# Taking ready and natural tiles in turn in the last two layers of a four-layer graph network

## The chip, the cores and the metric

The kernel runs on one core of a Trainium2 chip. The metric is the device time of one execution in microseconds (us). Of a core's engines, TensorE (PE in the rows, its weight loads PEld) multiplies and transposes, VectorE (DVE) and ScalarE (ACT) do elementwise work, GpSimd (POOL) small arithmetic on columns, and SyncE (SP) issues the transfers.

## The reference

Four layers on 4096 nodes with 128 features, each `x = x + layer(relu(layernorm(x)))`, all over the same dense 4096 x 4096 matrix `adj` in fp32. Layers 2 and 3 are those of the change:

```
# layer 2: normalized graph convolution
adj_hat = adj + I;  d = (rowsum(adj_hat) + 1e-8) ** -0.5
out2 = relu(((d[:, None] * adj_hat * d[None, :]) @ h) @ weight)
# layer 3: hyperbolic graph convolution
h3 = h_add(h_mul(h, embed), embed_bias)            # norms, tanh, arctanh, dot products per row
neigh = exp_map_zero(adj @ log_map_zero(h3))
out3 = h_add(h_mul(concat(h, neigh), layer), layer_bias)
```

Layer 0 is a normalized convolution too, layer 1 graph attention. The numbers in the text count layers from 0.

## The kernel before

**Tiles.** A layer's rows are cut into 8 blocks of 512, a block's 4096 columns into 4 quarters of 1024, and a quarter into 8 tiles of 128 columns. The product of a block, `adj[block] @ features`, is built up transposed in one PSUM bank (`OT`, 128 x 512), tile by tile, and needs each tile of `adj` transposed. fp32 values are split into a high and a low part (`hi`, `lo`) that TensorE multiplies in fp32r: three matmuls of 128 x 512 a tile (L571 to L573: hi x hi, lo x hi, hi x lo).

**Natural and ready tiles.** Most quarters are loaded from `adj` as they are ("natural"): four transposes of 128 x 128 write a tile to one of 4 PSUM buffers `TP` (L549), ScalarE copies it to `hi` (L846), VectorE subtracts to get `lo` (L1148). Ten of the 32 quarters were transposed in layer 0 and stored in DRAM (`at_scratch`, the list `STORED0`). In layers 2 and 3 they are loaded "ready": no transposes, and `hi` and `lo` read the quarter in SBUF directly. The stored quarters are (block, quarter): (0,0), (0,2), (1,1), (2,1), (2,3), (3,2), (4,2), (4,3), (5,3), (6,3); block 7 has none.

**The order.** `WORK` is the list of the 512 tiles of layers 2 and 3, and n is the place in it. At step n TensorE does `turn(n)` (if natural) and then `product(n - 3)` (LAG = 3), ScalarE `split_hi(n)`, VectorE `split_lo(n)`. In layer 3 the first six quarters of blocks 0 and 1 come in a row, then quarter 3 of both. `hi` and `lo` have 4 buffers. Quarters go into a ring of 4 slots in the order of `SEQ`; SyncE issues the load of quarter q + 4 when q has been turned (natural) or split (ready).

**The small work behind a block.** When a block's products end, its sums go through a chain of small steps, each pinned to a step number counted from `BASE[g]`, the end of the block ("post step"); it runs beside the next block's tiles. For layer 2: product with the weight (PE L588, post step 5), scaling and residual on VectorE (7, 8), layernorm (9 to 16, its last result is `hw`, L1064; it needs `rs`, a power that GpSimd computes), transposes of it (PE L597, step 18) and the embedding product (L603, step 20), squares (17, 18, 23, 24, ScalarE), dot products (24, 25, VectorE), logarithms and tanh on ScalarE at the steps LOGS2 = 21, TANH2 = 28, the coefficients `al` and `be` from GpSimd, applied on VectorE at MOBIUS2 = 33 to 35 (L1227, L1230, L1234), squares again, and a late logarithm (ScalarE at LOGS2B = 40, GpSimd's result `sc`) that VectorE needs at LATE2 = 45 (L1240). A block is 32 steps, so post steps 33 to 48 fall beside the first half of the block after the next, together with that block's predecessor's layernorm. GpSimd takes `rs` of block s only after the late logarithm of block s - 1. Layer 3's chain is shorter and starts every 28 steps: first norm `nth`, tanh, logarithm, `sc`, W3 to W3 + 2 on VectorE, a second `nth`, `be`, MOBIUS3. The step numbers follow from durations in us divided by an assumed time of a step, PACE2 = 1.1 and PACE3 = 1.05.

Of the kernel before, what the change touches and what calls it, by code (L numbers as in the profile page):

```python
# [37 lines left out]
AT_LAG = 2  # L38
# [24 lines left out]
for _o in range(BLOCKS):  # L63
    POST0.append(max(RUN_START[BELOW + _o + 1] - RUN_START[BELOW] + LAG + 4, POST0[-1] + POST0_STEPS if POST0 else 0))

STORED0 = [(0, 0), (0, 2), (6, 3), (5, 3), (4, 2), (4, 3), (3, 2), (2, 1), (2, 3), (1, 1)]
STORED2 = []
KEPT0 = [r >= BELOW and (b, j // QT) in STORED0 for r, (b, j1, j2) in enumerate(RUNS) for j in range(j1, j2)]
KEPT0_BEFORE = list(itertools.accumulate((int(k) for k in KEPT0), initial=0))
SEQ = ([(1, s, c) for s in range(BLOCKS) for c in range(QUARTERS)]  # L70
       + [(2, s, c) for s in range(2) for c in range(QUARTERS - 1)] + [(2, s, QUARTERS - 1) for s in range(2)]
       + [(2, s, c) for s in range(2, BLOCKS) for c in range(QUARTERS)])


# [48 lines left out]
def build(nc, x_d, adj_d, w0_d, b0_d, in2_d, w1_d, w2_d, b2_d, w3_d, b3_d, wg2_d, emb_d, lay_d, eb_d, lb_d, out_d):  # L123
    ctx = ExitStack()
    with ctx:
# [217 lines left out]
        STORED_AFTER = []
        for q, (p, s, c) in enumerate(SEQ):
            uses[q % QUARTERS] += 2 if p == 1 and (s, c) in STORED2 else 0
            STORED_AFTER.append(uses[q % QUARTERS])

        def slot_of0(k):
# [67 lines left out]
        def _(sp):  # L416
# [92 lines left out]
        def _(pe):  # L509
# [29 lines left out]
            def turn(n):  # L539
                _, _, j, q, _ = WORK[n]  # L540
                i, m = j % QT, NATURAL_BEFORE[n]
                if i == 0:
                    pe.wait_ge(adj_in[q % QUARTERS], 16 * IN_AFTER[q])
                if m >= BUFS:
                    before = NATURAL_BEFORE.index(m - BUFS + 1) - 1
                    if KEPT[before]:
                        pe.wait_ge(at_kept, KEPT0_BEFORE[-1] + KEPT_BEFORE[before] + 1)
                for r in range(R4):
                    mm = pe.transpose(TP[m % BUFS][:, r * P:(r + 1) * P],  # L549
                                      quarter[q % QUARTERS][:, r, i * P:(i + 1) * P], idf[:, :])  # L550
                mm.then_inc(turned, 1)

            def product(n):
                p, s, j, _, _ = WORK[n]
                e = s % 2
                y_hi, y_lo = FEATURES[p]
                if s == 0 and j % R4 == 0:
                    pe.wait_ge(y_ready, p * BLOCKS + j // R4 + 1)
                if j == 0:
# [5 lines left out]
                if p == 1 and j == TILES - 1:  # L565
# [154 lines left out]
        def _(act):  # L720
# [127 lines left out]

            def keep_at(n):

                act.wait_ge(lo_done, STEPS + n + 1)
                act.activation(unit_of(n), TP[NATURAL_BEFORE[n] % BUFS][:, :].rearrange("p (r m) -> p r m", r=R4),
                               ACT.Copy).then_inc(at_kept, 1)

            def store_at(n):

                _, s, j, q, _ = WORK[n]
                cols = slice((j % QT - 3) * P, (j % QT + 1) * P)
                act.wait_ge(at_kept, KEPT0_BEFORE[-1] + KEPT_BEFORE[n + 1])
                act.dma_start(at_d[s, j // QT, :, :, cols], quarter[q % QUARTERS][:, :, cols])\  # L860
                   .then_inc(at_stored[q % QUARTERS], 16)

            def take_sums(p, s, e):
# [85 lines left out]
            def gcn_passes():  # L949
                for n in range(len(WORK) + POST_STEPS):  # L950
                    if n < len(WORK):
                        split_hi(n)
                    if 0 <= n - AT_LAG < len(WORK) and KEPT[n - AT_LAG]:
                        keep_at(n - AT_LAG)
                    m = n - AT_LAG - 1
                    if 0 <= m < len(WORK) and KEPT[m] and WORK[m][2] % R4 == R4 - 1:
                        store_at(m)
                    for g in range(2 * BLOCKS):
# [582 lines left out]
```

## Time and profile before

| | |
|---|---|
| runs | 1489.52, 1490.99, 1492.05 us; median 1490.99 |
| the profiled execution | 1488.5 us, its span 1486.7 us |
| granted TensorE clock, mean | 0.962 of full |
| TensorE matmul, weight load busy | 1299.8, 1097.6 us |
| VectorE, ScalarE, GpSimd busy | 1173.1, 1061.9, 381.2 us |
| HBM read, written | 313.13, 23.07 MB |
| layers 2 and 3 | from about 853 to 1453 us, and a tail without tiles to the end |

The span is the time from the first to the last instruction; the time of an execution has 1.8 us more around it. Busy times of an engine say how much it did, not that it was the limit: what it waited for, and who waited for it, stands in other views.

### The profile page before, as it was taken

The numbers are of one execution on the slowest core, as the hardware profiler recorded it, in microseconds if no ns is written. First come the engines' busy times: TensorE is split into PE (matmuls) and PEld (weight loads), VectorE is DVE, ScalarE is ACT, GpSimd is POOL, SyncE is SP. The second block draws the span as 40 slices with busy tenths as digits, with TensorE's granted clock in tenths as the row PEclk, the third lists the DMA queues.
The fourth block names the chain that finished last, engine by engine and source line by source line (L and its number), as shares of the span: only waits on it lengthen the run. The fifth ranks groups of instructions, "written<-read, shape, count | busy, mean of one in ns | idle before, by whom it ended". The sixth has DMA issues, their size and how long they took to land.

```text
span 1486.7 us, 22889 instructions
## 1 busy us (share of the span) xinstructions
PE 1299.8 (87%) x8326; PEld 1097.6 (74%) x8326; DVE 1173.1 (79%) x1993; ACT 1061.9 (71%) x1916; POOL 381.2 (26%) x887
## 2 busy tenths in 40 slices
PE   5377998999948998899899899999999999999991
PEld 3256776888838988888888888677778777777781
DVE  3879996688789999999999477677777776777772
ACT  3457777677658998899888557667666767776672
POOL 0101002000000101110110103655555534555445
PEclk9779999999968999999999999999999999999996
DMA  9999975788835444444444566565565575566630
GB/s 330 391 374 361 360 292 203 306 324 331 336 144 179 161 171 170 170 170 170 162 149 171 200 227 226 212 221 198 220 226 204 201 268 219 197 254 237 234 100 14
DMA packets 80144, 337.66 MB, mean 227 GB/s; under 512 B 3616, under 2 KB 12960, under 8 KB 73376
## 3 DMA queue, kind: packets, MB, share of 16 engines
q1 hardware_dynamic: 68752, 315.11, 57.0%
q10 hardware_dynamic: 11280, 21.11, 3.8%
q8 instruction: 65, 1.06, 0.3%
q14 instruction: 47, 0.39, 0.1%
HBM read 313.13 MB, written 23.07 MB: 226 GB/s over the span
## 4 chain that ended last, share of the span: by engine, by line
PE 41%; DVE 33%; POOL 12%; DMA 4%; issue 3%; ACT 3%; SPq 3%; POOLq 0%; ACTq 0%
PE TP L549 7%; PE TP L637 6%; POOL ps L1423 5%; DVE ring L1310 5%; DVE ring L1300 5%; PE OT L571 5%; DVE R L1306 4%; PE OT L573 4%; PE OT L572 4%; PE OT L660 3%; DMA ring<-in_adj_dram 3%; PE OT L661 3%; PE OT L662 3%; DVE lo L1148 3%; DVE e_beside L1310 2%
## 5 line engine op out<-in xcount | busy, mean ns | idle before, releaser
L698 PE MATMUL OT<-H,ET 128*128 128x128 f32 x2048 | 284.8, 283 | 41.2 <-ACT ET L976 39.9
L1148 DVE TENSOR_TENSOR lo<-TP,hi 128x512 fp32r<-128x512 f32 x352 | 238.7, 687 | 101.7 <-ACT hi L846 99.5
L698 PEld LDWEIGHTS OT<-H,ET 128*128 128x128 f32 x2048 | 250.7, 193 | 66.0 <-ACT ET L976 62.1
L846 ACT ACTIVATE hi<-TP 128x512 fp32r<-128x512 f32 x352 | 205.5, 595 | 127.5 <-PE TP L549 126.3
L1101 DVE TENSOR_TENSOR lo<-TP,hi 128x512 fp32r<-128x512 f32 x256 | 172.3, 687 | 66.1 <-ACT hi L776 63.7
L776 ACT ACTIVATE hi<-TP 128x512 fp32r<-128x512 f32 x256 | 151.6, 597 | 101.4 <-PE TP L637 92.1
L549 PE MATMUL TP<-idf,ring 128*128 128x128 f32 x1408 | 210.5, 272 | 0.0
L549 PEld LDWEIGHTS TP<-idf,ring 128*128 128x128 f32 x1408 | 174.9, 140 | 46.3
L637 PE MATMUL TP<-idf,ring 128*128 128x128 f32 x1024 | 158.5, 279 | 21.8 <-DMA ring<-in_adj_dram 21.8
L637 PEld LDWEIGHTS TP<-idf,ring 128*128 128x128 f32 x1024 | 131.8, 145 | 60.0 <-DMA ring<-in_adj_dram 16.6
L976 ACT ACTIVATE ET<-TP 128x512 f32<-128x512 f32 x256 | 143.1, 628 | 12.4 <-PE TP L683 12.4
L660 PE MATMUL OT<-hi,YA_hi 128*128 128x512 f32 x256 | 125.1, 489 | 29.6 <-DVE lo L1101 11.7
L1148 DVE TENSOR_TENSOR lo<-ring,hi 128x512 fp32r<-128x512 f32 x160 | 106.0, 687 | 50.4 <-ACT hi L846 49.8
L571 PE MATMUL OT<-hi,YB_hi 128*128 128x512 f32 x256 | 118.9, 464 | 13.0 <-DVE lo L1148 12.9
L571 PE MATMUL OT<-hi,YA_hi 128*128 128x512 f32 x256 | 119.5, 467 | 6.9 <-DVE lo L1148 5.4
L1381 POOL TENSOR_TENSOR ps<-ve,nhalf 128x4 f32<-128x4 f32 x8 | 24.1, 3012 | 394.8 <-DVE ve L1048 394.8
L846 ACT ACTIVATE hi<-ring 128x512 fp32r<-128x512 f32 x160 | 94.8, 624 | 14.9 <-PE OT L573 11.0
L661 PE MATMUL OT<-lo,YA_hi 128*128 128x512 f32 x256 | 104.2, 407 | 0.0
L662 PE MATMUL OT<-hi,YA_lo 128*128 128x512 f32 x256 | 103.8, 406 | 0.0
L572 PE MATMUL OT<-lo,YA_hi 128*128 128x512 f32 x256 | 101.4, 396 | 0.0
L573 PE MATMUL OT<-hi,YA_lo 128*128 128x512 f32 x256 | 101.2, 395 | 0.0
L573 PE MATMUL OT<-hi,YB_lo 128*128 128x512 f32 x256 | 101.0, 395 | 0.0
(181 smaller groups left out, 2688.5 us busy)
## 6 DMA issues: line engine op xcount, KB each, us to landing
ring<-in_adj_dram SPq DMA_DIRECT2D x124, 2048.0 KB, 7.9
ring<-at_scratch SPq DMA_DIRECT2D x20, 2048.0 KB, 7.9
at_scratch<-ring ACTq DMA_DIRECT2D x20, 1024.0 KB, 7.7
ring<-in_adj_dram SPq DMA_DIRECT2D x4, 1024.0 KB, 7.6
H<-in_L_gnn_inlayer_dram SPq DMA_DIRECT2D x2, 1024.0 KB, 8.2
e_beside<-in_L_gnn_inlayer_dram SPq DMA_DIRECT2D x2, 1024.0 KB, 13.6
out_dram<-X SPq DMA_DIRECT2D x8, 256.0 KB, 6.5
W<-in_L_gnn_W_dram ACTq DMA_DIRECT2D x1, 128.0 KB, 4.0
```

The costliest lines, as they stand in the source:

```text
L549: mm = pe.transpose(TP[m % BUFS][:, r * P:(r + 1) * P], quarter[q % QUARTERS][:, r, i * P:(i + 1) * P], idf[:, :])
L571: pe.matmul(OT[e][:, :], y_hi[:, j, :], a_hi, start=(j == 0), stop=False)
L572: pe.matmul(OT[e][:, :], y_hi[:, j, :], a_lo, start=False, stop=False)
L573: pe.matmul(OT[e][:, :], y_lo[:, j, :], a_hi, start=False, stop=(j == TILES - 1)).then_inc(spent, 1)
L637: mm = pe.transpose(TP[k % BUFS][:, i * P:(i + 1) * P], quarter[slot][:, i, (j % QT) * P:(j % QT + 1) * P], idf[:, :])
L660: pe.matmul(OT[r % 2][:, :], y_hi[:, j, :], a_hi, start=(j == j1), stop=False)
L661: pe.matmul(OT[r % 2][:, :], y_hi[:, j, :], a_lo, start=False, stop=False)
L698: mm = pe.matmul(OT[i // R4][:, r * P:(r + 1) * P], ET[:, g % BUFS, k, :], H[:, g * R4 + k, :], start=(g == 0 and k == 0), stop=(g == GROU ...
L776: act.activation(hi[:, k % BUFS, :], TP[k % BUFS][:, :], ACT.Copy).then_inc(hi_done, 1)
L846: act.activation(hi[:, n % BUFS, :].rearrange("p (r m) -> p r m", r=R4), src, ACT.Copy)\
L1101: dve.tensor_tensor(lo[:, k % BUFS, :], TP[k % BUFS][:, :], hi[:, k % BUFS, :].bitcast(F32), ALU.subtract).then_inc(lo_done, 1)
L1148: dve.tensor_tensor(lo[:, n % BUFS, :].rearrange("p (r m) -> p r m", r=R4), src, hi[:, n % BUFS, :].bitcast(F32).rearrange("p (r m) -> p r ...
```

## The change

Where a block has both ready and natural quarters, they are taken in pairs of one ready and one natural quarter, and the tiles of a pair alternate: ready, natural, ready, natural. Quarters without a partner follow whole. Block 0, 2 and 4 (two ready quarters each) alternate throughout, blocks 1, 3, 5 and 6 in their first 16 steps; block 7 is as it was. In layer 3 the six quarters at the start form three pairs. What the products of a block are, and how many, stays the same; `start` and `stop` of the sums go by the first and the last tile of a block instead of by column. A ring slot is given back at the last tile of its quarter (`LAST_IN`), so the two slots of a pair are given back together. The paces become 1.08 and 0.98; of the post steps this moves three, all in layer 3: W3 from 20 to 21, TANH3B from 28 to 29, MOBIUS3 from 33 to 34. Code for storing further quarters in layer 2, whose list was empty, is gone; it issued no instructions.

```diff
-SEQ = ([(1, s, c) for s in range(BLOCKS) for c in range(QUARTERS)]
-       + [(2, s, c) for s in range(2) for c in range(QUARTERS - 1)] + [(2, s, QUARTERS - 1) for s in range(2)]
-       + [(2, s, c) for s in range(2, BLOCKS) for c in range(QUARTERS)])
-WORK = [(p, s, QT * c + i, q, is_natural(p, s, c)) for q, (p, s, c) in enumerate(SEQ) for i in range(QT)]
-LAST_OF = {(p, s): n for n, (p, s, _, _, _) in enumerate(WORK)}
+def grouped(p, quarters):
+
+    ready = [c for c in quarters if c[1:] in STORED0]
+    others = [c for c in quarters if c[1:] not in STORED0]
+    pairs = min(len(ready), len(others))
+    return ([[ready[i], others[i]] for i in range(pairs)] + [[c] for c in ready[pairs:]] + [[c] for c in others[pairs:]])
+
+
+def of_blocks(p, blocks, columns):
+
+    return [(p, s, c) for s in blocks for c in columns]
+
+
+TURNS = [g for s in range(BLOCKS) for g in grouped(1, of_blocks(1, [s], range(QUARTERS)))]
+TURNS += grouped(2, of_blocks(2, range(2), range(QUARTERS - 1))) + grouped(2, of_blocks(2, range(2), [QUARTERS - 1]))
+TURNS += [g for s in range(2, BLOCKS) for g in grouped(2, of_blocks(2, [s], range(QUARTERS)))]
+SEQ = [q for g in TURNS for q in g]
+WORK = [(p, s, QT * c + i, SEQ.index((p, s, c)), is_natural(s, c)) for g in TURNS for i in range(QT) for p, s, c in g]
+FIRST_OF, LAST_OF, LAST_IN = {}, {}, {}
+for _n, (_p, _s, _, _q, _) in enumerate(WORK):
+    FIRST_OF.setdefault((_p, _s), _n)
+    LAST_OF[(_p, _s)] = LAST_IN[_q] = _n
+FEATURES_NEEDED = list(itertools.accumulate((p * BLOCKS + j // R4 + 1 for p, _, j, _, _ in WORK), max))
...
-PACE2, PACE3 = 1.1, 1.05
+PACE2, PACE3 = 1.08, 0.98
...
             def slot_free(q):
 
-                p, s, c = SEQ[q]
-                if p == 1 and (s, c) in STORED2:
-                    sp.wait_ge(at_stored[q % QUARTERS], 16 * STORED_AFTER[q])
-                elif is_natural(p, s, c):
-                    sp.wait_ge(turned, STEPS + NATURAL_BEFORE[(q + 1) * QT])
-                else:
-                    sp.wait_ge(lo_done, STEPS + (q + 1) * QT)
+                if WORK[LAST_IN[q]][4]:
+                    sp.wait_ge(turned, STEPS + NATURAL_BEFORE[LAST_IN[q] + 1])
+                else:
+                    sp.wait_ge(lo_done, STEPS + LAST_IN[q] + 1)
...
-                if s == 0 and j % R4 == 0:
-                    pe.wait_ge(y_ready, p * BLOCKS + j // R4 + 1)
-                if j == 0:
+                if n == 0 or FEATURES_NEEDED[n] > FEATURES_NEEDED[n - 1]:
+                    pe.wait_ge(y_ready, FEATURES_NEEDED[n])
+                if n == FIRST_OF[(p, s)]:
```

The instructions on TensorE in layer 2's block 1, which is ready in quarter 1. Before, in front of that quarter and in it:

```order
L549 MATMUL TP<-idf,ring 128x128 x4
L571 MATMUL OT<-hi,YA_hi 128x512
L572 MATMUL OT<-lo,YA_hi 128x512
L573 MATMUL OT<-hi,YA_lo 128x512
L571 MATMUL OT<-hi,YA_hi 128x512
L572 MATMUL OT<-lo,YA_hi 128x512
L573 MATMUL OT<-hi,YA_lo 128x512
L571 MATMUL OT<-hi,YA_hi 128x512
L572 MATMUL OT<-lo,YA_hi 128x512
L573 MATMUL OT<-hi,YA_lo 128x512
```

The same engine in the same block of the change, in its first half (its lines stand 5 further down):

```order
L554 MATMUL TP<-idf,ring 128x128 x4
L576 MATMUL OT<-hi,YA_hi 128x512
L577 MATMUL OT<-lo,YA_hi 128x512
L578 MATMUL OT<-hi,YA_lo 128x512
L576 MATMUL OT<-hi,YA_hi 128x512
L577 MATMUL OT<-lo,YA_hi 128x512
L578 MATMUL OT<-hi,YA_lo 128x512
L554 MATMUL TP<-idf,ring 128x128 x4
L576 MATMUL OT<-hi,YA_hi 128x512
L577 MATMUL OT<-lo,YA_hi 128x512
```

The four transposes stood in front of every product or of none for eight products; now they stand in front of every second.

The instructions on VectorE in layer 2's block 6, first half, from the residual (`X<-yw,X`, post step 8 of block 5) to the product with the late logarithm's result (`tw<-hv,sc`, post step 45 of block 4). Before:

```order
L1202 TENSOR_TENSOR X<-yw,X 128x512
L1148 TENSOR_TENSOR lo<-TP,hi 128x512
L1037 BN_STATS st<-X 128x6 x2
L1148 TENSOR_TENSOR lo<-TP,hi 128x512
L1037 BN_STATS st<-X 128x6 x2
L1148 TENSOR_TENSOR lo<-TP,hi 128x512
L1045 BN_AGGR mv<-st 128x2 x4
L1048 TENSOR_SCALAR ve<-mv 128x4
L1148 TENSOR_TENSOR lo<-TP,hi 128x512 x2
L1240 TENSOR_TENSOR tw<-hv,sc 128x512
```

The same place of the change (its lines stand 14 further up):

```order
L1188 TENSOR_TENSOR X<-yw,X 128x512
L1134 TENSOR_TENSOR lo<-TP,hi 128x512
L1023 BN_STATS st<-X 128x6 x2
L1134 TENSOR_TENSOR lo<-ring,hi 128x512
L1023 BN_STATS st<-X 128x6 x2
L1134 TENSOR_TENSOR lo<-TP,hi 128x512
L1031 BN_AGGR mv<-st 128x2 x4
L1034 TENSOR_SCALAR ve<-mv 128x4
L1134 TENSOR_TENSOR lo<-ring,hi 128x512
L1134 TENSOR_TENSOR lo<-TP,hi 128x512
L1226 TENSOR_TENSOR tw<-hv,sc 128x512
```

Every second split beside the late logarithm now reads the ring in SBUF instead of PSUM; the small operations between them are the same ones at the same steps.

## Rows read from the trace of the kernel before

**Rows 1.** Busy time by engine in a stretch: layer 3, products 312 to 480.

```profile
core 0: us, PE busy (x) PEld busy (x) DVE busy (x) ACT busy (x) POOL busy (x), PEclk, DMA share, GB/s
1224.90:1417.30 192.40, 182.09 (x1002) 146.82 (x1001) 136.69 (x254) 137.17 (x313) 98.94 (x251) 1.00 0.60 225
```

**Rows 2.** Timeline of TensorE: first matmuls of products, ready run, then natural.

```profile
870.31 0.39 PE L571 MATMUL OT<-hi,YA_hi 128*128 128x512 f32 x1
...
871.00 0.40 PE L571 MATMUL OT<-hi,YA_hi 128*128 128x512 f32 x1
...
873.90 0.48 PE L571 MATMUL OT<-hi,YA_hi 128*128 128x512 f32 x1
...
875.04 0.48 PE L571 MATMUL OT<-hi,YA_hi 128*128 128x512 f32 x1
...
877.32 0.48 PE L571 MATMUL OT<-hi,YA_hi 128*128 128x512 f32 x1
```

**Rows 3.** Waits from 853 us on: waiting engine and line, releaser, us, times, longest.

```profile
PEld OT L571 <- DVE lo L1148: 42.1, 66, 1.9
...
PE OT L571 <- DVE lo L1148: 18.3, 34, 1.7
...
DVE tw L1240 <- POOL sc L1423: 1.0, 2, 0.7
```

**Rows 4.** Timeline: one natural tile, transposes, `hi`, `lo`.

```profile
873.55 0.60 PE L549 MATMUL TP<-idf,ring 128*128 128x128 f32 x4
...
874.18 0.60 ACT L846 ACTIVATE hi<-TP 128x512 fp32r<-128x512 f32 x1 [0.54 <-PE TP L549]
...
874.81 0.69 DVE L1148 TENSOR_TENSOR lo<-TP,hi 128x512 fp32r<-128x512 f32 x1 [0.45 <-ACT hi L846]
```

**Rows 5.** Timeline of VectorE: one loop of layer 2's small work, blocks 5 and 6.

```profile
1060.86 0.41 DVE L1064 TENSOR_SCALAR hw<-yw 128x512 f32<-128x512 f32 x1
...
1082.95 0.69 DVE L1227 TENSOR_TENSOR hv<-pq,al 128x512 f32<-128x512 f32 x1 [3.01 <-POOL be L1423]
...
1100.28 0.41 DVE L1064 TENSOR_SCALAR hw<-yw 128x512 f32<-128x512 f32 x1
```

**Rows 6.** Line 1064, all eight `hw`: duration ns, first and last start.

```profile
L1064 DVE TENSOR_SCALAR hw<-yw x8: 412/415/423, 902.1 to 1178.3; 128x512 f32<-128x512 f32 x8
```

**Rows 7.** GpSimd in four stretches: late logarithm beside ready, natural; mix beside natural, ready.

```profile
928.79:938.95 10.16, 8.61 (x19) 1.00 0.56 208
1087.99:1095.67 7.68, 6.14 (x19) 1.00 0.72 273
994.44:1002.65 8.21, 6.61 (x19) 1.00 0.83 311
1112.63:1122.30 9.67, 8.14 (x19) 1.00 0.60 225
```

**Rows 8.** Timeline: block 2's `be`, one instruction of its late logarithm, its `hw`.

```profile
923.53 0.20 POOL L1423 TENSOR_TENSOR be<-ps 128x4 f32<-128x4 f32 x1
...
932.23 0.71 POOL L1423 TENSOR_TENSOR ps<-ps 128x4 f32<-128x4 f32 x1
...
943.47 0.42 DVE L1064 TENSOR_SCALAR hw<-yw 128x512 f32<-128x512 f32 x1
```

**Rows 9.** Timeline of GpSimd in layer 3: first `nth` and `be` of groups.

```profile
1295.43 0.20 POOL L1423 TENSOR_TENSOR be<-ps 128x4 f32<-128x4 f32 x1
...
1297.95 0.32 POOL L1427 TENSOR_SCALAR nth<-nth 128x4 f32<-128x4 f32 x1
...
1395.78 0.24 POOL L1427 TENSOR_SCALAR nth<-nth 128x4 f32<-128x4 f32 x1
...
1422.07 0.20 POOL L1423 TENSOR_TENSOR be<-ps 128x4 f32<-128x4 f32 x1
...
1460.13 0.24 POOL L1427 TENSOR_SCALAR nth<-nth 128x4 f32<-128x4 f32 x1
...
1480.97 0.20 POOL L1423 TENSOR_TENSOR be<-ps 128x4 f32<-128x4 f32 x1
```

**Rows 10.** Loads of ready quarters, line 499: time from issue to landing.

```profile
DMA to landing us min/median/max: 7.6/7.9/12.4
```

More of the change, by code:

```diff
@@ L66, with is_natural @@
 STORED0 = [(0, 0), (0, 2), (6, 3), (5, 3), (4, 2), (4, 3), (3, 2), (2, 1), (2, 3), (1, 1)]
-STORED2 = []
 KEPT0 = [r >= BELOW and (b, j // QT) in STORED0 for r, (b, j1, j2) in enumerate(RUNS) for j in range(j1, j2)]
 KEPT0_BEFORE = list(itertools.accumulate((int(k) for k in KEPT0), initial=0))
-SEQ = ([(1, s, c) for s in range(BLOCKS) for c in range(QUARTERS)]
-       + [(2, s, c) for s in range(2) for c in range(QUARTERS - 1)] + [(2, s, QUARTERS - 1) for s in range(2)]
-       + [(2, s, c) for s in range(2, BLOCKS) for c in range(QUARTERS)])
-def is_natural(p, s, c):
-    return (s, c) not in STORED0 and not (p == 2 and (s, c) in STORED2)
-WORK = [(p, s, QT * c + i, q, is_natural(p, s, c)) for q, (p, s, c) in enumerate(SEQ) for i in range(QT)]
-NATURAL_BEFORE = list(itertools.accumulate((int(u[4]) for u in WORK), initial=0))
-KEPT = [p == 1 and (s, j // QT) in STORED2 for p, s, j, _, _ in WORK]
-KEPT_BEFORE = list(itertools.accumulate((int(k) for k in KEPT), initial=0))
-LAST_OF = {(p, s): n for n, (p, s, _, _, _) in enumerate(WORK)}
+def grouped(p, quarters):
[9 more added lines that the diff above has]
+SEQ = [q for g in TURNS for q in g]
+def is_natural(s, c):
+    return (s, c) not in STORED0
+WORK = [(p, s, QT * c + i, SEQ.index((p, s, c)), is_natural(s, c)) for g in TURNS for i in range(QT) for p, s, c in g]
+NATURAL_BEFORE = list(itertools.accumulate((int(u[4]) for u in WORK), initial=0))
+FIRST_OF, LAST_OF, LAST_IN = {}, {}, {}
[3 more added lines that the diff above has]
+FEATURES_NEEDED = list(itertools.accumulate((p * BLOCKS + j // R4 + 1 for p, _, j, _, _ in WORK), max))
 BASE = []
@@ L342, in build @@
             STORED0_AFTER.append(uses[n % QUARTERS])
[L343 to L346, printed above, removed]
         def slot_of0(k):
@@ L494, in _ @@
                     slot_free(q - QUARTERS)
-                if is_natural(p, s, c):
+                if is_natural(s, c):
                     sp.dma_start(quarter[q % QUARTERS], adj_d[s * ROWS:(s + 1) * ROWS, c * QCOLS:(c + 1) * QCOLS]
@@ L543, in turn @@
                     pe.wait_ge(adj_in[q % QUARTERS], 16 * IN_AFTER[q])
[L544 to L547, printed above, removed]
                 for r in range(R4):
@@ L564, in product @@
                 pe.wait_ge(lo_done, STEPS + n + 1)
-                if p == 1 and j == TILES - 1:
+                if p == 1 and n == LAST_OF[(p, s)]:
                     for r in range(R4):
@@ L570, in product @@
                 a_hi, a_lo = hi[:, n % BUFS, :], lo[:, n % BUFS, :]
-                pe.matmul(OT[e][:, :], y_hi[:, j, :], a_hi, start=(j == 0), stop=False)
+                pe.matmul(OT[e][:, :], y_hi[:, j, :], a_hi, start=(n == FIRST_OF[(p, s)]), stop=False)
                 pe.matmul(OT[e][:, :], y_hi[:, j, :], a_lo, start=False, stop=False)
-                pe.matmul(OT[e][:, :], y_lo[:, j, :], a_hi, start=False, stop=(j == TILES - 1)).then_inc(spent, 1)
+                pe.matmul(OT[e][:, :], y_lo[:, j, :], a_hi, start=False, stop=(n == LAST_OF[(p, s)])).then_inc(spent, 1)
             def weigh(p, s, e):
@@ L847, in split_hi @@
                    .then_inc(hi_done, 1)
[L849 to L861, printed above, removed]
             def take_sums(p, s, e):
@@ L952, in gcn_passes @@
                         split_hi(n)
[L953 to L957, printed above, removed]
                     for g in range(2 * BLOCKS):
```

## The prediction

> **What bounds the kernel now.** The change touches layers 2 and 3 alone, so I first cut the trace into stretches. The stretch of layer 3's steady part, products 312 to 480, took 192.40 us at a granted clock of 1.00, with TensorE busy for 182.09 of them (the busy time of pipelined matmuls, so not proof that it is full) and the DMA engines for 0.60 [rows 1]. Next, the steps in order of time, TensorE alone. In a run of ready tiles two products start 0.69 to 0.70 us apart; in a run of natural tiles, with four transposes in front of each product, 1.14 us [rows 2]. A transposed tile thus costs 0.44 us more. In the two layers 352 tiles are natural and 160 ready (the counts of L1148 by form, and of the kernel's table), which makes 352 x 1.14 + 160 x 0.70 = 513 us. The two layers took about 600 (from 853 to 1453 us). I put the small products that follow each block (idr, weigh, turn_h, embed_h) at about 45, an estimate from the 0.9 to 1.7 us by which a product with such work in front starts later. The waits list bears out the rest: TensorE's weight load stood waiting for VectorE's `lo` 42.1 us in 66 places, and the matmul behind it 18.3 in 34, partly in the same gaps [rows 3]. **So no order of tiles can give back more than about 42 us**, as the number of products and transposes does not change.
>
> Why does `lo` come late? Three things compete. (a) The split chain of one tile: transposes at 873.55, `hi` to 874.78, `lo` to 875.50, product at 877.32 [rows 2, 4]; a natural run has 1.8 us to spare. In an alternating run the product follows the transposes by three products and one other turn, 3 x 0.70 + 0.44 + 0.35 = 2.9 us after their start (0.35 from 873.55 to 873.90), against 1.95 needed: 0.9 us to spare. (b) VectorE's own load: its extra operations at post steps 7 to 16. (c) The chain of one block's small work, which runs over VectorE, ScalarE and GpSimd and is tied to the next block's: `hw` ended a loop at 1060.86 and at 1100.28, 39.4 us [rows 5], and the eight `hw` run from 902.1 to 1178.3, 39.5 us each on average [rows 6], although a block with one ready quarter needs only 24 x 1.14 + 8 x 0.70 + 4.0 = 37.0 us of TensorE and one with two 33.5. That the loops hardly differ says that this chain, not TensorE, sets layer 2's pace.
>
> **The chain and the ready tiles.** I compared the same 19 GpSimd instructions in two places each. The late logarithm took 10.16 us beside ready tiles and 7.68 beside natural ones; the mix 9.67 beside ready and 8.21 beside natural [rows 7]. So ready splits (both inputs in SBUF) hold GpSimd up: by 2.48 us over about 6 of them, 0.41 each, and by 1.46 over 6 of them in the mix. The Trainium skill (GPSIMD Engine Reference, section 1, Specifications) says that GpSimd's SBUF interfaces are shared with VectorE and contend with its instructions that have two SBUF inputs; this case's trace agrees, 2.48 us in the late logarithm. Read to the letter it lets every one of the ready splits in such a stretch hold GpSimd, whether or not one of its instructions is starting; the sum would then be that of rival D below instead of mine.
>
> **The change, part by part.**
>
> *Layer 2, first half of a block* (from `be` to the next `hw`, post steps 33 to 48). Today a block such as 6 is natural here and takes from 1082.95 to 1100.28, 17.3 us; block 2, whose quarters 1 and 3 are ready, took from 923.73 to 943.47, 19.7 [rows 5, 8]. The change moves the ready quarter of blocks 3, 5 and 6 from the second half to here, and blocks 2 and 4 alternate throughout, as do the first 48 steps of layer 3: six such halves. In an alternating half only about 4 ready splits meet the late logarithm, 4 x 0.41 = 1.7, so 17.3 + 1.7 = 19.0 us (bounds 17.3 and 19.7). TensorE needs only 16 x 0.92 + 1.4 = 16.1 there, so its time is not what counts.
>
> *Layer 2, second half* (from `hw` to `be`). It took 22.1 us in blocks with quarter 3 ready [rows 5]. Natural, the mix loses its 1.46 us: 20.6; TensorE's own need is 15 x 1.14 + 2.6 = 19.7, so it fits. Loop: 19.0 + 20.6 = 39.6 against 39.4, so **+0.2 for each of six loops, +1.2**. Between the `hw` of blocks 6 and 7 now stand 32 natural tiles in a row: 32 x 1.14 + 4.0 = 40.5, **+1.1**. Block 1's ready tiles meet only the first block's normalization, whose operations a pure run has no room for and an alternating one has: **-1**, an estimate. Layer 2 with the first 48 steps of layer 3: **about +1.5** (from -9, were the holding nil and only TensorE's 37.0 counted, to +6, with 19.7 and a full loss).
>
> *Layer 3, products 312 to 480.* Today's floor is 56 x 0.70 + 112 x 1.14 + 6 x 1.7 = 177.1 us, so 15.3 of the 192.4 are waits [rows 1]. They come where post work meets a pure ready run (VectorE has 0.69 us of split in steps of 0.70). The load is lighter here: a group's chain from `nth` to `be` took 26.3 us beside natural tiles and 20.8 with no splits at all [rows 9], and from `be` to the next `nth` 2.5 [rows 9]. Its least length lies between; I take 24 (the middle, since the steps that space the work out are shorter in an alternating run), add 8 held instructions of 0.41 and the 2.5, and have 29.8 us for a group in alternating tiles, where TensorE needs 28 x 0.92 + 1.7 = 27.5. Four of six groups are mostly so; the other two have 16 natural tiles and TensorE's 31.0. With 0.8 us of local waits each: 4 x 29.8 + 2 x 31.0 + 4.8 = 186 us, **-6** (bounds -12 and 0). W3, TANH3B and MOBIUS3 one step later (PACE3 0.98) cost nothing: the step is covered by the next group's tiles, and after the last tile no split stands between.
>
> *The ring.* Two quarters are now given back together and two loads wait for the pair behind them, 16 steps = 14.7 us and 1.4 to 2.6 of small products. The longest time of such a load, in a pair issued together, was 12.4 us, and twice the median is 15.8 [rows 10]. I take 0. The cover is one pair of tiles: without it each of some six places would cost 1 us.
>
> Sum: 1488.5 (the profiled execution; its span of 1486.7 and 1.8 around it) + 1.5 - 6 = **1484.0**. The profiled execution stood 2.5 under the median of the runs shown, 1490.99, so I predict **1486.5**. Less than 0.2%, 3 us, is about what a measurement of this kernel can't tell from no change.
>
> **The rivals.**
> B, *the waits vanish*: alternating evens VectorE's load, 0.69 in 0.92 us on average, and the chain follows. For it: `lo` waits are TensorE's only large ones. Against it: the loops of 39.4 us whatever the tiles. It would give layer 2's -9 and layer 3's -9: 1470.5 as profiled, 1473.
> C, *nothing comes of it*: as many waits as now, at other places, 1491 +- 3. For it: both halves of the loop trade the same 1.5 us.
> D, *slower*: every ready split beside a running chain holds GpSimd, 0.41 for 8 instead of 4 in each late logarithm, 1.7 x 6 = +10, and layer 3 gains nothing: 1488.5 + 1.5 + 10 - 3 = 1497 as profiled, 1499.5. (-3: `hw` waits hide part.) It decides from the point at which a held instruction costs some 0.6 us instead of 0.41, since 24 + 32 of them then eat the 4.5 of the forecast. For it: single instructions of 0.20 that took 0.71 in block 2's stretch [rows 8].
> E, *the loads come late*: 6 x 1 to 2 us, 1492 to 1498; the 12.4 us speak against it, and I count it with D.
>
> **How the numbers follow.** Forecast 0.45, B 0.15, C 0.18, D with E 0.22. The forecast's own range is 1481 to 1490; toward B and D the range goes to 1475 and 1497. Faster by over 0.2%: most of the forecast (0.38) and B, 0.53. Within: the rest of it and C less a little, 0.22. Slower: 0.25.
>
> **What would show it.** The mean distance of two `hw` stays near 39.5 us in layer 2 (37 or less: B). From `be` to `hw` 19 us in blocks 3 to 6, from `hw` to `be` 20 to 21. The late logarithm near 9.3 us in place of 7.7. Products 312 to 480 in about 186 us. VectorE idle for GpSimd's `sc` (L1240 of before) for 1 to 2 us in each block, where today it is 1.0 in all [rows 3]. Loads land before their first use. I am wrong if the late logarithm stays at 7.7 us, or if layer 3's groups take 31 us or more.

## The result, and the profile after

The changed kernel takes **1484.51 us** (median of 5 runs, 1483.88 to 1484.89), the kernel before on the same chip 1490.94 (5 runs, 1489.52 to 1492.05). The ratio is 0.9959, with a 95% interval of 0.9944 to 0.9973: 0.4% faster. The forecast was 1486.5 in a range of 1475 to 1497. The profiled execution took 1484.3 us with a span of 1482.5, before 1488.5 with 1486.7.

To see where the 4.2 us of the spans are, the two layers are cut at the same products in both kernels (n counts their tiles; a stretch begins with the product of its first n). First the kernel after, busy time by engine in five stretches: n = 0 to 48, 48 to 256, 256 to 304, 312 to 480, and 480 to the last. After the stretch stands its length.

```profile
core 0: us, PE busy (x) PEld busy (x) DVE busy (x) ACT busy (x) POOL busy (x), PEclk, DMA share, GB/s
856.17:903.67 47.50, 47.44 (x268) 39.25 (x269) 40.06 (x85) 30.81 (x57) 2.52 (x3) 1.00 0.53 199
903.67:1161.58 257.91, 245.56 (x1411) 199.18 (x1410) 187.56 (x411) 173.41 (x429) 141.94 (x386) 1.00 0.58 221
1161.58:1218.11 56.53, 51.51 (x272) 40.58 (x270) 41.77 (x86) 38.24 (x93) 30.72 (x77) 0.97 0.46 173
1227.17:1413.14 185.97, 182.09 (x1004) 146.90 (x1002) 135.24 (x254) 136.68 (x312) 102.44 (x250) 1.00 0.63 245
1413.14:1448.84 35.70, 35.70 (x216) 29.95 (x215) 24.81 (x45) 23.76 (x55) 16.87 (x51) 1.00 0.24 74
```

The same of the kernel before for the first three; the fourth is [rows 1], and the fifth took 35.65.

```profile
853.96:903.78 49.82, 49.40 (x277) 40.02 (x277) 40.07 (x85) 30.67 (x55) 2.52 (x3) 1.00 0.60 220
903.78:1160.27 256.49, 246.79 (x1403) 198.20 (x1402) 185.73 (x410) 173.77 (x431) 141.55 (x384) 1.00 0.58 215
1160.27:1215.78 55.51, 50.99 (x278) 40.16 (x276) 42.95 (x87) 38.38 (x93) 28.08 (x80) 1.00 0.63 233
```

The reader is to see one large difference: layer 3's steady part, 192.47 to 185.97 us with the same starts in both, **-6.5**. TensorE did the same work there (182.09 us busy in both), so only waits went. Layer 2's first block with its neighbour gained 2.3, its other blocks lost 1.4, and the passage to layer 3 lost 1.0. With the short stretch n = 304 to 312 (9.07, now 9.06) the two layers went from 599.0 to 592.7, -6.3. In the spans that is partly hidden, because the unchanged layers 0 and 1 ended 2.2 us later in this profile (n = 0 at 856.17 instead of 853.96). That is scatter: the changed kernels below, which have those layers unchanged too, come to n = 0 between 854 and 858.

In the waits from 853 us on, the ones that answer to [rows 3] (waiting engine, tile and line, releaser; us in all, times, longest us):

```profile
PEld OT L576 <- DVE lo L1134: 31.8, 53, 2.3
...
PE OT L576 <- DVE lo L1134: 14.3, 30, 2.1
```

TensorE's weight load waits for `lo` 31.8 us instead of 42.1, and the matmul behind it 14.3 instead of 18.3. These are the waits that left. GpSimd's own busy time did not fall: 141.55 us before and 141.94 after in the second stretch, 98.94 [rows 1] and 102.44 in the fourth. So the change did not free GpSimd, and in layer 2 the loop of the chain stayed as long as it was. Line 1050 is now `hw` (duration ns, first and last start):

```profile
L1050 DVE TENSOR_SCALAR hw<-yw x8: 416/420/423, 901.7 to 1179.3; 128x512 f32<-128x512 f32 x8
```

Seven loops in 277.6 us are 39.7 each, where before they were 39.5 [rows 6]. One of them, block 4's second and block 5's first half, both alternating, in the timeline of VectorE (start, duration; in brackets the wait ahead of it):

```profile
1020.82 0.42 DVE L1050 TENSOR_SCALAR hw<-yw 128x512 f32<-128x512 f32 x1
...
1042.47 0.69 DVE L1213 TENSOR_TENSOR hv<-pq,al 128x512 f32<-128x512 f32 x1 [3.01 <-POOL be L1409]
...
1055.97 0.69 DVE L1226 TENSOR_TENSOR tw<-hv,sc 128x512 f32<-128x512 f32 x1 [0.60 <-POOL sc L1409]
...
1060.50 0.42 DVE L1050 TENSOR_SCALAR hw<-yw 128x512 f32<-128x512 f32 x1
```

From `hw` to the step that takes `be` it is 21.7 us and from there to the next `hw` 18.0, where before a loop had 22.1 and 17.3 [rows 5]: the ready tiles' cost moved from one half into both. The wait of 3.01 us for `be` stands there as before. The late logarithm of that loop on GpSimd, the same 19 instructions as in [rows 7]:

```profile
1007.64:1016.27 8.63, 7.12 (x19) 1.00 0.00 0
```

It took 8.63 us beside alternating tiles (natural 7.68, ready 10.16 [rows 7]).

### The profile page after: what moved, and what is told of

It reads as the page before. It is cut to its first block, busy times and chain, and to the rows that moved or that the text cites. A ratio compares the mean times of both kernels' runs of the same rounds, so it can differ in the third digit from the quotient of the medians.

```text
span 1482.5 us, 22886 instructions
## 1 busy us (share of the span) xinstructions
PE 1305.4 (88%) x8326; PEld 1106.2 (75%) x8326; DVE 1173.0 (79%) x1993; ACT 1062.3 (72%) x1916; POOL 387.8 (26%) x887
## 4 chain that ended last, share of the span: by engine, by line
PE 39%; DVE 33%; POOL 13%; DMA 5%; ACT 4%; issue 4%; SPq 3%; POOLq 0%; ACTq 0%
PE TP L554 6%; PE TP L642 6%; POOL ps L1409 6%; DVE ring L1296 5%; DVE ring L1286 5%; PE OT L576 4%; DVE R L1292 4%; PE OT L578 4%; DMA ring<-in_adj_dram 4%; PE OT L577 4%; PE OT L665 3%; PE OT L666 3%; PE OT L667 3%; DVE e_beside L1296 3%; DVE e_beside L1286 2%
## 5 line engine op out<-in xcount | busy, mean ns | idle before, releaser
L642 PE MATMUL TP<-idf,ring 128*128 128x128 f32 x1024 | 160.8, 282 | 21.7 <-DMA ring<-in_adj_dram 21.7
L642 PEld LDWEIGHTS TP<-idf,ring 128*128 128x128 f32 x1024 | 133.7, 146 | 60.6 <-DMA ring<-in_adj_dram 17.3
L1134 DVE TENSOR_TENSOR lo<-ring,hi 128x512 fp32r<-128x512 f32 x160 | 110.0, 687 | 41.9 <-ACT hi L851 40.9
L851 ACT ACTIVATE hi<-ring 128x512 fp32r<-128x512 f32 x160 | 100.3, 627 | 11.1 <-PE OT L578 4.0
## 6 DMA issues: line engine op xcount, KB each, us to landing
e_beside<-in_L_gnn_inlayer_dram SPq DMA_DIRECT2D x2, 1024.0 KB, 12.8
```

The lines of the kernel that those rows point to most:

```text
L642: mm = pe.transpose(TP[k % BUFS][:, i * P:(i + 1) * P], quarter[slot][:, i, (j % QT) * P:(j % QT + 1) * P], idf[:, :])
L851: act.activation(hi[:, n % BUFS, :].rearrange("p (r m) -> p r m", r=R4), src, ACT.Copy)\
L1134: dve.tensor_tensor(lo[:, n % BUFS, :].rearrange("p (r m) -> p r m", r=R4), src, hi[:, n % BUFS, :].bitcast(F32).rearrange("p (r m) -> p r ...
```

## The experiments

Two theories stood against each other. **Held GpSimd**: a split with both inputs in SBUF holds GpSimd up, the chain of small work over GpSimd sets layer 2's loops, so alternating only spreads the cost there, while layer 3, whose chain is shorter, gains from the evener load. **VectorE's load**: the pure ready run fills VectorE (0.69 of each 0.70 us), and the slower GpSimd is a side effect of no weight. A third question was how much of the gain the paces give without any turn. The stretch times below are those of n = 0 to 48, 48 to 256, 256 to 304 and 312 to 480; before: 49.8, 256.5, 55.5, 192.5; after: 47.5, 257.9, 56.5, 186.0.

### Layer 3 alone, layer 2 alone

```diff
 def grouped(p, quarters):
+    if p == 1:
+        return [[c] for c in quarters]
```

> Layer 2 in the order of before, layer 3 in turn, paces of the change. My theory (layer 2's loops are set by the chain of small work, so turns give nothing there; all of the gain is layer 3's): 1484 to 1486 us, 5 to 7 us under before; layer 2's eight hw 39.4 to 39.5 us apart. Rival 1 (both layers gain, layer 2 about half): 1487 to 1489. Rival 2 (the paces gave it): also 1484 to 1486, but then the paces alone do as well.

Measured 1487.19 us, ratio 0.9976 (0.9966 to 0.9986); stretches 49.8, 257.2, 56.6, 186.1. Busy time of the fourth:

```profile
1230.38:1416.45 186.07, 182.18 (x1003) 146.92 (x1002) 135.22 (x254) 136.71 (x312) 102.69 (x250) 1.00 0.63 245
```

The other half of the change, with `p == 2` in that condition and the old paces:

> Layer 2 in turn, layer 3 in the order of before, paces of before. My theory: 1490 to 1492 us, no change; hw 39.7 us apart. Rival 1 (layer 2 gives half): 1487 to 1488, hw 39.0 or less.

Measured 1488.28, ratio 0.9988 (0.9979 to 0.9996); stretches 47.5, 257.2, 55.5, 192.5.

```profile
1224.17:1416.66 192.49, 182.22 (x1004) 146.89 (x1002) 136.78 (x254) 137.21 (x313) 98.42 (x251) 1.00 0.60 225
```

So the 6.5 us of layer 3 come from layer 3's own edit (186.07 with it, 192.49 without), and the 2.3 of the first stretch from layer 2's. The medians add up: -3.6 and -2.5 against the kernel before of that batch, 1490.76, make -6.1; the whole change had -6.4. Both expectations missed in the same point: layer 2's order was to give nothing, and it gives 2.5 us. Note that n = 48 to 256 took 257.2 in the first of the two, where nothing in it was changed: 0.7 us is scatter in that stretch, and half of the change's +1.4 could be that.

### The turn without the paces, the paces without the turn

```diff
-PACE2, PACE3 = 1.08, 0.98
+PACE2, PACE3 = 1.1, 1.05
```

> The change with the paces of before: in layer 3 W3 at step 20, TANH3B at 28, MOBIUS3 at 33. My theory: the three steps are covered by other tiles, so 1484 to 1486 us; VectorE may wait up to 0.9 us longer for sc in groups of alternating tiles (TensorE's spare covers it). Rival 2 (the later steps took the waits for GpSimd away): 1487 to 1490.

Measured 1487.94, ratio 0.9984 (0.9975 to 0.9993); stretches 47.5, 259.0, 56.6, 188.9. The second puts the new paces into the kernel before:

> The kernel before with the paces of the change, nothing else. My theory: 1490 to 1492 us, unchanged; W3 one step later takes up to 1 us off two of the waits of before. Rival 2: 1485 to 1487.

Measured 1488.33, ratio 0.9986 (0.9977 to 0.9995); stretches 49.8, 256.4, 56.5, 189.8. The fourth stretch of each, old paces with the turn and then new paces without it:

```profile
1229.52:1418.39 188.87, 184.10 (x1004) 147.73 (x1002) 135.76 (x254) 137.45 (x313) 100.92 (x254) 0.99 0.62 241
```

```profile
1227.35:1417.17 189.82, 181.49 (x1004) 146.91 (x1001) 136.12 (x254) 136.42 (x312) 101.16 (x250) 1.00 0.61 227
```

Layer 3's 6.5 us are two gains that add: the turn gives 3.6 to 3.8 (192.5 to 188.9; 189.8 to 186.0) and the three moved steps 2.7 to 2.9 (192.5 to 189.8; 188.9 to 186.0). The prediction and both expectations here had put the second at nothing. The kernel with the old paces also had TensorE's granted clock down twice, for a few us each: to a mean of 0.68 between 942.34 and 947.34 us, which goes with its longer second stretch (259.0), and to 0.54 between 1254.50 and 1257.86, in the fourth. At product 347 it stood 1.0 us behind the change, and the other 1.9 us came later, at a granted clock of 1.00. Without the turn no such drop lies in the fourth stretch of either kernel, so the 2.7 is the cleaner number.

Where does the gain of the steps show? VectorE takes its instructions in order, so while one waits at the head, the splits behind it wait too. W3's first step is `hv` behind `sc`, kernel after:

```profile
DVE hv L1238 <- POOL sc L1409: 2.4, 3, 1.6
```

and with the old paces:

```profile
DVE hv L1238 <- POOL sc L1409: 5.7, 3, 2.7
```

One step earlier, VectorE reaches that instruction longer before GpSimd's result is there. The wait at MOBIUS3's first step, `yw` behind `be`, was no shorter with the new paces: 12.3 us in 4 places, with the old ones 11.4 in 5. TensorE's weight loads waited 10.9 us for `lo` instead of 12.8. Which of the three steps gave the gain is asked further down.

### Ready tiles split from PSUM

This is the experiment between the two theories. The split of a ready tile keeps its number, place and size; only its first input is taken from a PSUM buffer instead of the quarter in SBUF. That buffer holds the last natural tile, so the kernel leaves out the right `lo` of its ready tiles; it is there for its time alone.

```diff
-                    src = quarter[q % QUARTERS][:, :, j % QT * P:(j % QT + 1) * P]
+                    src = TP[(NATURAL_BEFORE[n] - 1) % BUFS][:, :].rearrange("p (r m) -> p r m", r=R4)
```

> The change, but VectorE's split of a ready tile takes its first input from a PSUM buffer (the last natural tile's, so lo of ready tiles is wrong); the same number and length of VectorE instructions. Theory (a split with both inputs in SBUF holds GpSimd, and the chain over GpSimd sets layer 2's loops): the late logarithm falls from 10.9 to 10.1 us after hv, be to hw from 18.4 to 17.6, loops to 39.0 or less, layer 3's groups 0.5 us shorter; in all 4 to 8 us under the change, 1477 to 1481. Rival (VectorE's own load makes the difference, GpSimd is not held): unchanged, 1484 to 1486.

Measured 1466.12, ratio 0.9836 (0.9822 to 0.9849) to the kernel before (1490.51 in this batch); stretches 47.5, 250.2, 53.8, 179.9. The second and fourth stretch:

```profile
904.20:1154.35 250.15, 243.21 (x1411) 199.10 (x1410) 186.46 (x411) 173.54 (x429) 128.63 (x386) 1.00 0.60 228
...
1217.20:1397.05 179.85, 179.10 (x1003) 147.12 (x1002) 135.30 (x254) 136.63 (x312) 89.26 (x250) 1.00 0.65 250
```

The same number of GpSimd instructions (386 and 250) took 128.63 instead of 141.94 us and 89.26 instead of 102.44. VectorE's busy time is the same within 1.1 us. Was the split itself perhaps shorter? Groups of instructions by line, mean ns behind the busy time, this kernel and then the one after:

```profile
L1134 DVE TENSOR_TENSOR lo<-TP,hi 128x512 fp32r<-128x512 f32 x512 | 342.9, 687 | 146.8 <-ACT hi L851 144.5
```

```profile
L1134 DVE TENSOR_TENSOR lo<-TP,hi 128x512 fp32r<-128x512 f32 x352 | 240.1, 688 | 104.1 <-ACT hi L851 102.8
...
L1134 DVE TENSOR_TENSOR lo<-ring,hi 128x512 fp32r<-128x512 f32 x160 | 110.0, 687 | 41.9 <-ACT hi L851 40.9
```

No: 687 ns from either. The same edit in the kernel before:

> The kernel before with the same edit (lo of ready tiles from a PSUM buffer). Theory: in block 2 the late logarithm falls from 12.5 to 10.1 us, be to hw from 19.9 to 17.6; hw to be from 21.9 to 20.7 where quarter 3 is ready; in all 5 to 10 us under before, 1481 to 1486. Rival: unchanged, 1490 to 1492, the waits being those of pure ready runs on VectorE.

Measured 1476.98, ratio 0.991 (0.9896 to 0.9923); stretches 49.8, 250.8, 54.9, 185.3.

```profile
903.81:1154.59 250.78, 244.12 (x1404) 198.00 (x1403) 185.53 (x410) 174.16 (x431) 128.31 (x385) 1.00 0.59 220
...
1218.53:1403.81 185.28, 180.24 (x1003) 146.67 (x1002) 136.58 (x254) 137.07 (x313) 87.34 (x252) 1.00 0.63 233
```

**With no ready split holding GpSimd, the order of before is 13.5 us faster (1490.51 to 1476.98) and that of the change about 18; the theory of VectorE's load falls for layer 2.** Both gains are larger than was expected (5 to 10 and 4 to 8). In layer 2 the stretch fell to about 250 in either order: once GpSimd is free, the turn is worth 0.6 us, no more than the scatter. In layer 3 the turn and the three moved steps together are still worth 5.4 us (185.3 to 179.9, the first with the old paces, the second with the new). So layer 3's gain does not come from holding GpSimd less; that it is VectorE's evener load fits, and is not shown, and how the 5.4 divide between turn and steps here was not measured. Layer 3 then stands at 179.9, near the floor of 177 that the prediction worked out. Single instructions show what held means; the power `rs` in GpSimd's timeline, block 2's in the kernel after and in this one:

```profile
977.16 1.63 POOL L1365 TENSOR_TENSOR rs<-ve,nhalf 128x4 f32<-128x4 f32 x1
```

```profile
974.15 1.04 POOL L1365 TENSOR_TENSOR rs<-ve,nhalf 128x4 f32<-128x4 f32 x1
```

The Trainium skill (GPSIMD Engine Reference, section 1, Specifications) says that GpSimd contends for SBUF with those VectorE instructions that read two inputs from there. By that rule the source of one input decides, not the length of the split; the trace agrees: 13.3 us of GpSimd's time in the one stretch and 13.2 in the other.

### Where the pairs stand, and one step of slack

With the cause known, three kernels try to use it. In the first, a block's natural quarters come first and its pairs last, in layer 2's blocks from 1 on (blocks 1, 3, 5 and 6 change by it):

```diff
-    return ([[ready[i], others[i]] for i in range(pairs)] + [[c] for c in ready[pairs:]] + [[c] for c in others[pairs:]])
+    pairs_of = [[ready[i], others[i]] for i in range(pairs)]
+    if p == 1 and quarters[0][1] > 0:
+        pairs_of = [[ready[i], others[i - pairs]] for i in range(pairs)]
+        return [[c] for c in others[:len(others) - pairs]] + pairs_of
+    return (pairs_of + [[c] for c in ready[pairs:]] + [[c] for c in others[pairs:]])
```

> The change, but in layer 2's blocks 1, 3, 5 and 6 the two unpaired natural quarters come first and the pair last. Theory: be to hw 17.6 instead of 18.4 in blocks 3, 5 and 6, hw to be 21.4 instead of 20.7 in them: it cancels, within 1 us of the change, 1483 to 1486. Rival (first half is where VectorE is loaded, so natural tiles there take the waits away): loops 38.5 or less, 3 us under the change.

Measured 1486.34, ratio 0.9968 (0.9956 to 0.9979); stretches 50.2, 255.1, 57.6, 185.9. The loops were 41.1, 38.6, 39.7, 38.6, 38.6, 38.6, 39.2 us, where the change has 40.3, 39.7, 39.2, 39.7, 39.2, 40.5, 39.2. Where the first half of a block is natural again, it takes 17.3 us from `be` to `hw` instead of 18.0 to 18.2, as the late logarithm lies beside natural tiles; and the 32 natural tiles in a row (40.5) are gone. The first stretch loses the 2.3 us that the change had given it and 0.4 more, and the passage to layer 3 another 1.0. The second kernel takes layer 2's copy of `pq` and the dot products behind it one step earlier:

```diff
-TURN_H, EMBED_H, TAKE_PQ2, DOT2 = 18, 20, 22, 24
+TURN_H, EMBED_H, TAKE_PQ2, DOT2 = 18, 20, 21, 23
```

> The change, with layer 2's copy of pq at post step 21 instead of 22 and the dot products at 23 instead of 24. Theory (the chain sets the loop, and its one slack is the wait of the mix for the dot products): hw to be 0.7 to 1.1 us shorter where both halves alternate, seven loops 3 to 6 us shorter, 1479 to 1482. Rival (TensorE or VectorE's load sets the loop): unchanged, 1484 to 1486.

Measured 1480.2, ratio 0.9938 (0.9926 to 0.995); stretches 47.5, 255.8, 55.7, 185.9. All eight `hw`:

```profile
L1050 DVE TENSOR_SCALAR hw<-yw x8: 417/420/423, 900.6 to 1176.1; 128x512 f32<-128x512 f32 x8
```

That is 39.4 a loop instead of 39.7, and 2.2 us on the stretch from one step of two small operations: where both halves alternate, the way from `hw` to `be` fell from 21.6 to 20.8 us, and where the second half is natural it stayed at 21.0. The chain sets the pace of the first kind; the time is within what was expected (1479 to 1482). The third has both, with pairs last only where they gain:

```diff
+    if p == 1 and quarters[0][1] in (3, 5, 6):
+        return [[c] for c in others[:2]] + [[ready[0], others[2]]]
...
-TURN_H, EMBED_H, TAKE_PQ2, DOT2 = 18, 20, 22, 24
+TURN_H, EMBED_H, TAKE_PQ2, DOT2 = 18, 20, 21, 23
```

> The kernel with the earlier dot products, and in layer 2's blocks 3, 5 and 6 the pair of ready and natural quarter last (block 1 keeps it first). Theory (ready splits beside the late logarithm hold GpSimd for 0.8 us, beside the mix for 0.7, and natural halves leave it alone; which half a pair is put in matters by TensorE's need of each half): loops 38.0 to 38.6 us, products 48 to 256 in 253 to 254 us instead of 255.8, 1478 to 1480 us. Rival (it cancels, the pair only moves the holding): 255 to 256, 1480 to 1481.

Measured **1477.58**, ratio 0.9915 (0.99 to 0.993) to the kernel before (1490.26 in this batch), and so faster than both kernels; stretches 47.5, 252.4, 55.6, 186.0. Line 1052 is `hw` here; then the second stretch:

```profile
L1052 DVE TENSOR_SCALAR hw<-yw x8: 415/418/423, 900.8 to 1172.9; 128x512 f32<-128x512 f32 x8
```

```profile
902.77:1155.15 252.38, 243.92 (x1411) 199.28 (x1410) 185.96 (x411) 174.40 (x429) 139.06 (x386) 1.00 0.59 226
```

38.9 us a loop, somewhat more than the 38.0 to 38.6 expected, and 5.5 us less than the change in that stretch.

### How far layer 3's steps go

The next kernel is the one just shown with PACE3 at 0.92, which moves layer 3's steps further (LOGS3 to 16, W3 22, TANH3B 30, MOBIUS3 36):

```diff
-PACE2, PACE3 = 1.08, 0.98
+PACE2, PACE3 = 1.08, 0.92
```

> The same with PACE3 0.92: LOGS3 16, W3 22, TANH3B 30, MOBIUS3 36. Theory (a step placed before GpSimd's result is there holds VectorE's splits behind it; one placed later costs nothing): products 312 to 480 another 1 to 3 us shorter, 183 to 185, as VectorE still waits 12.3 us for be there; 1475 to 1478 us in all. Rival (one step was enough, further delay only lengthens the chain to the next group): 186 or more.

Measured 1477.7, ratio 0.9916 (0.9902 to 0.993), no different from the 1477.58 of the kernel it was built on:

```profile
1219.32:1404.70 185.38, 182.10 (x1003) 146.77 (x1001) 135.91 (x255) 135.61 (x312) 106.25 (x250) 1.00 0.63 246
1404.70:1440.70 36.00, 35.81 (x216) 29.86 (x214) 24.58 (x45) 24.36 (x55) 17.32 (x49) 1.00 0.23 73
```

0.6 us less in the steady part and 0.3 more behind it. The steady part came out between what the theory (183 to 185) and its rival (186 or more) had said. The paces' gain is all but used up with the change's step numbers. Which of the three moved steps gave it? Two kernels, run once each, are the change with part of the moves undone. TANH3B and MOBIUS3 back at 28 and 33, W3 at 21:

```diff
-_sq2 = (W3 + 5) * PACE3 + 0.8
+_sq2 = (W3 + 4) * PACE3 + 0.8
```

> The change with W3 at 21 but TANH3B at 28 and MOBIUS3 at 33 as before. If the gain of the paces is VectorE's wait for sc (5.7 us with the old paces, 2.4 with the new): products 312 to 480 in 186 to 187 us. If it is the wait for be at MOBIUS3: 188 to 189.

```profile
1228.91:1416.98 188.07, 183.75 (x1003) 146.55 (x1002) 135.91 (x254) 137.37 (x313) 99.02 (x253) 1.00 0.62 242
```

and MOBIUS3 alone back at 33:

```diff
-MOBIUS3 = at_step(_sq2 + MIX_US - 0.8, PACE3)
+MOBIUS3 = at_step(_sq2 + MIX_US - 0.8, PACE3) - 1
```

> The change with MOBIUS3 at 33 as before, W3 at 21 and TANH3B at 29 kept. Products 312 to 480 took 186.0 us in the change and 188.1 with W3 alone moved. If VectorE's place for the mix (MOBIUS3) is worth the missing 2.1 us: 188 here. If ScalarE's place for the second tanh is (it stood in front of hi splits, waiting for nth): 186 here.

```profile
1230.08:1418.61 188.53, 183.22 (x1003) 147.03 (x1002) 135.68 (x254) 137.04 (x312) 100.95 (x250) 1.00 0.62 241
```

One execution each: 1488.09 and 1489.78 us. Layer 3's steady part is 188.1 and 188.5 against 186.0 with all three moved and 188.9 with none. So with the other two moved, MOBIUS3's step is worth 2.5 of the 2.9 us, and W3 at 21 without the others at most 0.8. Yet W3 alone had already brought VectorE's wait for `sc` down, from 5.7 us to 2.5. That wait is therefore not what the gain hangs on.

VectorE's wait for `be` at MOBIUS3, with MOBIUS3 at 33 and then in the change at 34, and last in the kernel with PACE3 0.92:

```profile
DVE yw L1213 <- POOL be L1409: 14.5, 5, 3.2
```

```profile
DVE yw L1213 <- POOL be L1409: 12.3, 4, 3.1
```

```profile
DVE yw L1215 <- POOL be L1411: 2.0, 3, 0.7
```

From 33 to 34 the wait fell by 2.2 us and TensorE's weight loads waited 10.9 us for `lo` instead of 13.1. That fits a VectorE held too early at that step. But with the wait for `be` almost gone, in the third row, only 0.6 us more was gained (the wait for `sc` rose again there, from 2.4 to 4.4 us). So the length of such a wait doesn't price the step, and how MOBIUS3's step brings its 2.5 us stays open.

## Why the prediction was right where it was, and which steps missed

*The cause* was right for layer 2: ready splits hold GpSimd, the chain of small work sets the loops, and alternating gives little there. It was shown by the two kernels that split from PSUM. That the gain is mostly layer 3's was right too; its parts were not, see *Layer 3*.

*Layer 2, first half of a block*: predicted 19.0 us (bounds 17.3 and 19.7), measured 18.0 to 18.2. The direction was right, but the term "4 held instructions of 0.41" was over-sized: in the late logarithm GpSimd was busy 7.12 us instead of 6.14 beside natural tiles [rows 7], 1.0 instead of 1.7. Its length was 8.63 us, where 9.3 was predicted and 7.7 would have refuted the step. In six of the eight blocks, before in two, `rs` behind it was held as well (1.63 instead of 1.04), which the prediction had not counted.

*Layer 2, second half*: predicted 20.6 where it is natural, measured 21.0 in four of five and 22.2 in the first. Where it alternates it took 21.6, for which no number had been given.

*The loops*: predicted 39.6 and one of 40.5; measured 39.7 in the mean, with 39.2 to 40.3 and, for the 32 natural tiles in a row, 40.5. A first half below the forecast and a second half above it are partly why the loop fits. The prediction's sum for layer 2 with the first 48 steps of layer 3 was +1.5; it came out at -2.3 + 1.4 + 1.0 = +0.1. Of the difference of 1.4, 1.3 lie in block 1's "-1, an estimate", which was -2.3; the rest is within the 0.7 us of scatter.

*Layer 3*: predicted 192.4 to 186, measured 192.5 to 186.0. The total is right, but **the step "W3, TANH3B and MOBIUS3 one step later (PACE3 0.98) cost nothing" failed**: they give 2.7 to 2.9 us, and only 3.6 are the turn's. The step had asked whether a later step delays something, and never what the earlier place costs. The profile of before had rows to ask it by, VectorE's waits at W3 and at MOBIUS3 in that stretch:

```profile
DVE yw L1227 <- POOL be L1423: 8.1, 5, 3.4
DVE hv L1252 <- POOL sc L1423: 5.7, 3, 2.9
```

The runs put most of the gain on MOBIUS3 (2.5 us), and don't show by what. The groups of 28 products took 30.8, 30.2, 30.9 and 30.1 us and then 31.2 and 32.7, where 4 of 30.6 and 2 of 31.8 were predicted, but only with the moved steps; with the turn alone the first four were 32.2, 31.1, 30.8 and 31.1, at the 31 us that the prediction had named as the sign of being wrong. That 186 came out was luck in part: a right total from wrong parts.

*VectorE's wait for the late logarithm's `sc`*: predicted 1 to 2 us in each block. Measured, over the two layers:

```profile
DVE tw L1226 <- POOL sc L1409: 4.7, 7, 1.1
```

4.7 in 7 places, 0.7 each. It grew from 1.0 as foreseen but less, by the same over-sized count.

*The loads*: predicted to land in time. The slowest ready load took 12.1 us from issue to landing and the slowest natural one 13.7, against a cover of 14.7 and more, and TensorE waited for none of them. Lines 508 and 505, in this order:

```profile
DMA to landing us min/median/max: 7.7/8.1/12.1
```

```profile
DMA to landing us min/median/max: 7.4/9.3/13.7
```

*The rivals*: B (the waits vanish, 1473) did not come, as 31.8 us of weight-load waits remain; with GpSimd freed as well, 1466 was measured, in a kernel that leaves out the right `lo` of ready tiles. D (a held instruction at every split) is refuted by the 8.63 us. The point from which the prediction let D decide, 0.6 us for a held instruction, is wrong by its own numbers: 56 instructions of 0.19 more are 10.6 us, and the 4.5 of the forecast are eaten at about 0.49. *The own time*: predicted 1484.0, profiled 1484.3; the layers themselves gained 6.3 instead of 4.5, and 2.2 of scatter ahead of them brought the two together, which is luck. By the medians the change gave 6.4 against 4.5 predicted.

*The 1.0 us at the passage to layer 3* (n = 256 to 304) was not in the prediction. A longer wait for `lo` is enough to account for it; the last section has the rows.

## What to carry to other kernels

When the same instructions of an engine take longer in one place than in another, look at what another engine reads at that time: the fix may be the source of an operand rather than the order of the work. When small steps are pinned to places in an in-order queue, cost both directions of a move: one step later of one operation was worth 2.5 us here and two further steps nearly nothing, and the length of the wait in front of it told neither. When the work around a chain is reordered, put the longest stretch of the chain beside the work that doesn't disturb it.

## What was not expected of the hardware

**A VectorE subtraction of 128x512 took 687 ns with its first input in PSUM and 687 with it in SBUF**, so in this kernel the choice costs VectorE nothing, while it costs GpSimd 13 us in each of two stretches (141.94 and 128.63; 102.44 and 89.26) and the whole kernel about 18 us (1484.51 and 1466.12). That a real ready tile can be had in PSUM at no cost is not shown: the experiment read other data there.

**TensorE's clock fell after a wait in some runs and not in others.** In the changed kernel the passage to layer 3 has a wait of 2.05 us for `lo`, behind which matmuls last 0.63 to 0.79 us instead of 0.4 to 0.5. TensorE's timeline, then the busy time and granted clock (last but two) of two stretches there:

```profile
1202.33 0.50 PE L576 MATMUL OT<-hi,YB_hi 128*128 128x512 f32 x1 [2.05 <-DVE lo L1134]
...
1203.53 0.79 PE L576 MATMUL OT<-hi,YB_hi 128*128 128x512 f32 x1 [0.23 <-DVE lo L1134]
...
1204.12 0.63 PE L577 MATMUL OT<-lo,YB_hi 128*128 128x512 f32 x1
```

```profile
1200.00:1203.40 3.40, 1.24 (x6) 0.52 (x4) 2.42 (x5) 0.00 (x0) 0.69 (x4) 0.96 1.03 422
1203.40:1206.00 2.60, 2.47 (x8) 2.08 (x9) 1.96 (x4) 1.89 (x10) 0.00 (x0) 0.50 1.02 414
```

The granted clock is 0.50, the lower of the two levels (1.2 GHz), for these 2.6 us, and the stretch is 1.0 us longer than before. In the kernel before the wait at this place was 1.37 us, and the clock stayed at 1.00:

```profile
1199.50 0.50 PE L571 MATMUL OT<-hi,YB_hi 128*128 128x512 f32 x1 [1.37 <-DVE lo L1148]
```

It would be easy to put the 1.0 us down to the clock. The kernel with the turn and the old paces speaks against it: the same wait, no fall of the clock, and a stretch just as long (n = 256 to 304).

```profile
1204.65 0.50 PE L576 MATMUL OT<-hi,YB_hi 128*128 128x512 f32 x1 [2.09 <-DVE lo L1134]
```

```profile
1163.88:1220.43 56.55, 50.81 (x271) 39.42 (x270) 41.70 (x86) 38.10 (x93) 30.73 (x77) 1.00 0.45 173
```

With the dots early the wait is 1.47 us and the stretch 55.7, also at 1.00. So the longer wait is enough for the 1.0 us; that the time lost to the clock came out of waits that would have followed fits, and is not shown. In the kernel with the paces alone it is the other way round: the wait is 1.37 us as before, the clock fell about 2 us behind it, and the stretch took 56.5 instead of 55.5. At this place the clock fell after waits of 2.05 to 2.08 us (the change, layer 3 alone, pairs last) and after one of 1.37, and it did not after others of 2.09, 1.47 and 1.37. What decides it is not shown here.
